# Five small reorderings in an eight-core attention kernel: key weights in two loads, logits by pairs, head outputs together, values ahead of key sums, one block on GpSimd

## The edit

The key weights of each half are stored and loaded as two blocks of two channel tiles (256 KB each, not one of 512 KB), and `absorbed` waits for each block. The first logit tile multiplies the high and the low context by channel tiles 0 and 1 before it comes to 2 and 3. In `weighted_last` the output of channel tile 0 moves behind the last-but-one channel tile, beside that of tile 1. In the tail three of four value tiles, not two, are projected ahead of the key sums; VectorE scales the query block before it takes the key sums; and the last of the four quadrants of `q_t` is written by GpSimd.

```diff
@@ -138,7 +138,7 @@
 
         at[0] = cr_at
         wq_sb = place("wq_sb", [P, KT, KT, P])
-        wkt_sb = place("wkt_sb", [P, KT, D])
+        wkt_sb = place("wkt_sb", [P, HALVES, 2, MPH, D // 2])
 
         at[0] = ct_at
         w_sb = {n: place(n + "_sb", [P, KT, D]) for n in TAIL_WEIGHTS}
@@ -268,8 +268,8 @@
             def query_weights(m):
                 sp.dma_start(wq_sb[:, m, :, :], wq[m]).then_inc(in_wq[m], 16)
 
-            def key_weights(h):
-                sp.dma_start(wkt_sb[:, h * MPH:(h + 1) * MPH, :], wkt[h]).then_inc(in_wkt[h], 16)
+            def key_weights(h, part):
+                sp.dma_start(wkt_sb[:, h, part, :, :], wkt[h, part]).then_inc(in_wkt[2 * h + part], 16)
 
             def context_t(i):
                 a, b = CT_LOADS[i]
@@ -277,13 +277,15 @@
 
             query_weights(0)
             query_weights(1)
-            key_weights(0)
+            key_weights(0, 0)
+            key_weights(0, 1)
             for i in range(3):
                 context_t(i)
             query_weights(2)
             query_weights(3)
             context_t(3)
-            key_weights(1)
+            key_weights(1, 0)
+            key_weights(1, 1)
             for i in range(4, len(CT_LOADS)):
                 context_t(i)
             sp.dma_start(const[:, :, :], consts).then_inc(S["in_const"], 16)
@@ -371,14 +373,15 @@
 
             def absorbed(h):
 
-                pe.wait_ge(in_wkt[h], 16)
                 if h:
                     pe.wait_ge(S["qp_lo_set"], 2)
                 pe.wait_ge(S["q_set"], (h + 1) * MPH)
                 for kt in range(KT):
+                    if kt % 2 == 0:
+                        pe.wait_ge(in_wkt[2 * h + kt // 2], 16)
                     for i in range(MPH):
                         m = h * MPH + i
-                        last = pe.matmul(ps[:, 4 + kt, i * GC:(i + 1) * GC], wkt_sb[:, m, kt * P:kt * P + P],
+                        last = pe.matmul(ps[:, 4 + kt, i * GC:(i + 1) * GC], wkt_sb[:, h, kt // 2, i, kt % 2 * P:kt % 2 * P + P],
                                          q_blk[:, m, :, :].rearrange("p j t -> p (j t)"), start=True, stop=True)
                         if i == MPH - 1 and kt % 2:
                             last.then_inc(S["qp_mm"], 1)
@@ -399,14 +402,15 @@
                 if h == 0 and t in part_of:
                     pe.wait_ge(S["ct_hi_set"], part_of[t])
                 o, c = ps[:, n % 2, 0:HC], slice(h * HC, h * HC + HC)
-                for kt in range(KT):
-                    if t == 0 and kt % 2 == 0:
-                        pe.wait_ge(S["qp_hi_set"], 2 * h + kt // 2 + 1)
-                    pe.matmul(o, ct_hi[:, t, kt, :], qp_hi[:, kt, c], start=kt == 0, stop=False)
-                if h == 0 and t in part_of:
-                    pe.wait_ge(S["ct_lo_set"], part_of[t])
-                for kt in range(KT):
-                    pe.matmul(o, ct_lo[:, t, kt, :], qp_hi[:, kt, c], start=False, stop=False)
+                for ins in ((0, 1), (2, 3)) if h == t == 0 else (range(KT),):
+                    if t == 0:
+                        pe.wait_ge(S["qp_hi_set"], 2 * h + (2 if ins[-1] == KT - 1 else 1))
+                    for kt in ins:
+                        pe.matmul(o, ct_hi[:, t, kt, :], qp_hi[:, kt, c], start=kt == 0, stop=False)
+                    if h == 0 and t in part_of:
+                        pe.wait_ge(S["ct_lo_set"], part_of[t])
+                    for kt in ins:
+                        pe.matmul(o, ct_lo[:, t, kt, :], qp_hi[:, kt, c], start=False, stop=False)
                 for kt in range(KT):
                     if t == 0 and kt % 2 == 0:
                         pe.wait_ge(S["qp_lo_set"], 2 * h + kt // 2 + 1)
@@ -502,8 +506,10 @@
                         pe.matmul(o, cr_hi[:, t, d], lo, start=False, stop=False)
                         last = pe.matmul(o, cr_lo[:, t, d], hi, start=False, stop=i == 1)
                     last.then_inc(S["pv_last"], 1)
-                    if dt:
-                        head_output(1, dt - 1)
+                    if dt == KT - 2:
+                        head_output(1, 0)
+                        head_output(1, 1)
+                head_output(1, KT - 2)
                 head_output(1, KT - 1)
 
             def output_half(h):
@@ -609,12 +615,12 @@
             last.then_inc(S["spread_mm"], 1)
             pe.wait_ge(in_w["w_v"], 16)
             pe.wait_ge(S["pad_set"], 1)
-            project(4, w_sb["w_v"], cen, range(2))
+            project(4, w_sb["w_v"], cen, range(3))
 
             pe.wait_ge(S["ek_exp"], 1)
             pe.matmul(ps[:, 7, 0:KT * TQ], const[:, C_GROUP, :], ek[:, :, :].rearrange("p m t -> p (m t)"),
                       start=True, stop=True).then_inc(S["ksum_mm"], 1)
-            project(4, w_sb["w_v"], cen, range(2, KT)).then_inc(S["proj_v"], 1)
+            project(4, w_sb["w_v"], cen, range(3, KT)).then_inc(S["proj_v"], 1)
             stay_busy(4, 6)
 
             pe.wait_ge(S["v_rows_t"], HPT)
@@ -629,7 +635,8 @@
 
             pe.wait_ge(S["rows_zero"], 2)
             pe.wait_ge(S["k_rows"], HPT)
-            pe.wait_ge(S["q_rows"], HPT)
+            pe.wait_ge(S["q_rows"], HPT - 1)
+            pe.wait_ge(S["q_last"], 1)
             for g in range(NG):
                 last = pe.matmul(ps[:, 2 + g // 2, g % 2 * GW:(g % 2 + 1) * GW], k_flat[:, g * P:(g + 1) * P],
                                  q_flat[:, g * GW:(g + 1) * GW], start=True, stop=True)
@@ -1158,17 +1165,18 @@
                               ALU.subtract).then_inc(S["eq_sub"], 1)
             dve.wait_ge(S["eq_exp"], TB // HD)
             link(dve.tensor_reduce(q_mx[:, :, :].rearrange("p m b -> p (m b)"), q_rows, AX_X, ALU.add))
-            q_whole = mark(dve.reciprocal(q_over[:, :, :], q_mx[:, :, :]))
+            link(dve.reciprocal(q_over[:, :, :], q_mx[:, :, :]))
+            q_share = mark(dve.tensor_tensor(q_rows, q_rows, over(q_over[:, :, :].rearrange("p m b -> p (m b)"), HD), ALU.mult))
             dve.wait_ge(S["ksum_mm"], 1)
             dve.wait_ge(S["ek_sub"], 1)
             link(dve.tensor_reduce(km[:, 1, 0:TQ], over_tiles(7), AX_X, ALU.add))
             dve.reciprocal(r_k[:, :], km[:, 1, 0:TQ]).then_inc(S["r_k_set"], 1)
-            dve.wait_ge(S["dve_chain"], q_whole)
-            link(dve.tensor_tensor(q_rows, q_rows, over(q_over[:, :, :].rearrange("p m b -> p (m b)"), HD), ALU.mult))
-            link(dve.transpose(eq[:, :, :], q_tr[:, :, :]))
+            dve.wait_ge(S["dve_chain"], q_share)
+            dve.transpose(eq[:, :, :], q_tr[:, :, :]).then_inc(S["eq_set"], 1)
             dve.wait_ge(S["r_k_set"], 2)
+            dve.wait_ge(S["eq_set"], 1)
             dve.wait_ge(S["rows_zero"], 2)
-            for j in range(HPT):
+            for j in range(HPT - 1):
                 o = slice(HD * j, HD * (j + 1))
                 dve.tensor_tensor(q_t[0:HD, :, j * KT:(j + 1) * KT], eq[o, :, 0:TQ].rearrange("p m t -> p t m"), over(r_k[o, :], KT),
                                   ALU.mult).then_inc(S["q_rows"], 1)
@@ -1339,6 +1347,11 @@
             pool.tensor_tensor(ek[:, :, :], ek[:, :, :], tiles_over(rstd_row[:, 0:TQ], KT), ALU.mult).then_inc(S["ek_sub"], 1)
             pool.wait_ge(S["r_k_set"], 1)
             pool.tensor_tensor(r_k[:, :], r_k[:, :], rstd_row[:, 0:TQ], ALU.mult).then_inc(S["r_k_set"], 1)
+            pool.wait_ge(S["r_k_set"], 2)
+            pool.wait_ge(S["eq_set"], 1)
+            o = slice(HD * (HPT - 1), HD * HPT)
+            pool.tensor_tensor(q_t[0:HD, :, (HPT - 1) * KT:HPT * KT], eq[o, :, 0:TQ].rearrange("p m t -> p t m"),
+                               over(r_k[o, :], KT), ALU.mult).then_inc(S["q_last"], 1)
 
 
 def kernel(**inputs):
@@ -1362,7 +1375,7 @@
         "bv": np.broadcast_to(a["L0_xattn_bv"], (P, D)),
         "consts": np.stack(consts, 1).astype(np.float32),
         "wq": a["L0_xattn_Wq"].reshape(KT, P, KT, P).transpose(2, 1, 0, 3),
-        "wkt": tiles(a["L0_xattn_Wk"].T).reshape(P, HALVES, MPH, D).transpose(1, 0, 2, 3),
+        "wkt": tiles(a["L0_xattn_Wk"].T).reshape(P, HALVES, MPH, 2, D // 2).transpose(1, 3, 0, 2, 4),
     }
     later = {
         "wv": tiles(a["L0_xattn_Wv"]), "wo": tiles(a["L0_xattn_Wo"]),
```

More of the change, by code:

```diff
@@ L227, in perceiver @@
             "res_half wo_sum wo_mean x1_set cen_split mix_split relu_split proj_q proj_k proj_v km_set spread_mm "
-            "ek_sub ek_exp eq_sub eq_exp ksum_mm k_rows q_rows rows_zero k_top r_k_set v_rows_t vt_mm v_copied g_mm g_set "
+            "ek_sub ek_exp eq_sub eq_exp ksum_mm k_rows q_rows q_last eq_set rows_zero k_top r_k_set v_rows_t vt_mm v_copied g_mm g_set "
             "g_last_set share_set h_mean h_added h_mm o_last_set x2_set r_mixed mix_k k_mm r_mm "
@@ L233, in perceiver @@
         in_wq = [sem(f"in_wq{m}") for m in range(KT)]
-        in_wkt = [sem(f"in_wkt{h}") for h in range(HALVES)]
+        in_wkt = [sem(f"in_wkt{i}") for i in range(2 * HALVES)]
         in_w = {n: sem("in_" + n) for n in TAIL_WEIGHTS + LAST_WEIGHTS}
```

## What the kernel has to compute

```python
def reference(x, ctx_1024, ...):
    x = x + _L0_xattn_ref(_layernorm(x), ctx_1024, ctx_1024, Wq, bq, Wk, bk, Wv, bv, Wo, bo)
    x = x + _L0_attn_ref(_layernorm(x), W_Q, W_K, W_V)
    x = x + _L0_ffn_ref(_layernorm(x), W_r, W_k, W_v, mu_r, mu_k)
    return x

# _L0_xattn_ref
    logits = jnp.einsum('bhqd,bhkd->bhqk', qh, kh) / np.sqrt(D_HEAD)
    out = jnp.einsum('bhqk,bhkd->bhqd', softmax(logits), vh)
    return out.transpose(0, 2, 1, 3).reshape(Bq, Qlen, D) @ Wo + bo
# _L0_attn_ref, per token: H heads of hd channels
    sK = softmax(jnp.swapaxes(K, -1, -2), axis=-1)
    tran_V = jnp.einsum('bldh,blhe->blde', sK, V)
    out = jnp.einsum('blhd,blde->blhe', softmax(Q, axis=-1), tran_V)
```

## The kernel as it stood

| | before |
|---|---|
| time, median of 3 runs | 153.03 us (152.23 to 153.5) |
| the profiled execution's own time | 151.73 us |
| its span on the slowest core | 149.9 us (the cores: 148.2 to 149.9) |
| TensorE (PE) busy | 141.8 us, 95% of the span |
| VectorE (DVE), ScalarE (ACT), GpSimd (POOL) busy | 118.0, 82.0, 14.7 us |
| shares of the chain that ended last | PE 82%, DVE 7%, DMA 5%, issue 2%, ACT 2% |
| granted TensorE clock, all eight cores | 0.993 to 1.000 of full speed |
| mean of one 128x264 matmul on line 443 | 289 ns |

### One profiled run, no edit

One profiled execution on the slowest core, in us unless ns is written; L12 is line 12 of the kernel. 1 busy time (PEld: TensorE's weight loads), 2 busy tenths in 40 slices (PEclk: granted clock), 3 DMA queues, 4 the chain that ended last, 5 costly groups with the idle time before them and its releaser, 6 DMA issues.

```text
span 149.9 us, 3103 instructions; the slowest of 8 cores (148.2 to 149.9 us)
## 1 busy us (share of the span) xinstructions
PE 141.8 (95%) x1276; PEld 138.0 (92%) x1276; DVE 118.0 (79%) x222; ACT 82.0 (55%) x141; POOL 14.7 (10%) x33
## 2 busy tenths in 40 slices
PE   7999999999999999999999999999999889888980
PEld 7889999999999999999999999999999789765980
DVE  0367095988799999794899999999799488769881
ACT  3176447876685687724657762652934604745400
POOL 4200000000000000020000020596000101200000
PEclk9999999999999999999999999999999999999999
DMA  6899999998000000089999100715253000000000
GB/s 87 233 299 339 333 326 343 330 330 317 15 7 0 0 0 4 0 225 298 257 321 313 59 0 4 236 44 173 111 168 111 0 7 0 4 0 0 0 4 18
DMA packets 4189, 19.93 MB, mean 133 GB/s; under 512 B 720, under 2 KB 848, under 8 KB 2256
## 3 DMA queue, kind: packets, MB, share of 16 engines
q1 hardware_dynamic: 4176, 19.74, 42.6%
HBM read 19.68 MB, written 0.07 MB: 132 GB/s over the span
## 4 chain that ended last, share of the span: by engine, by line
PE 82%; DVE 7%; DMA 5%; issue 2%; ACT 2%; SPq 1%; DVEq 0%
PE ps L405 11%; PE ps L409 10%; PE ps L413 10%; PE ps L443 10%; PE ps L449 10%; PE ps L444 10%; DMA wkt_sb<-in_wkt 5%; PE ps L333 4%; PE ps L487 3%; PE ps L381 3%; PE ps L524 2%; PE ps L357 1%; PE ps L345 1%; PE ps L533 1%; ACT v_t L820 1%
## 5 line engine op out<-in xcount | busy, mean ns | idle before, releaser
L443 PE MATMUL ps<-p_hi,cr_hi 128*128 128x264 f32 x120 | 31.0, 289 | 0.0
L444 PE MATMUL ps<-p_hi,cr_lo 128*128 128x264 f32 x120 | 30.4, 284 | 0.0
L444 PEld LDWEIGHTS ps<-p_hi,cr_lo 128*128 128x128 f32 x120 | 22.7, 189 | 0.0
L443 PEld LDWEIGHTS ps<-p_hi,cr_hi 128*128 128x128 f32 x120 | 22.6, 188 | 0.0
L405 PE MATMUL ps<-qp_hi,ct_hi 128*128 128x264 f32 x128 | 21.7, 290 | 0.0
L409 PE MATMUL ps<-qp_hi,ct_lo 128*128 128x264 f32 x128 | 20.9, 285 | 0.0
L413 PE MATMUL ps<-qp_lo,ct_hi 128*128 128x264 f32 x128 | 20.8, 284 | 0.0
L449 PE MATMUL ps<-p_lo,cr_hi 128*128 128x264 f32 x120 | 19.5, 285 | 0.0
L707 ACT ACTIVATE sc<-ps 128x264 f32<-128x264 f32 x32 | 12.4, 390 | 12.2 <-PE ps L413 11.2
L405 PEld LDWEIGHTS ps<-qp_hi,ct_hi 128*128 128x128 f32 x128 | 17.8, 188 | 0.3 <-ACT qp_hi L701 0.2
L409 PEld LDWEIGHTS ps<-qp_hi,ct_lo 128*128 128x128 f32 x128 | 17.7, 188 | 0.0
(11 more groups left out here) (207 smaller groups left out, 239.4 us busy)
## 6 DMA issues: line engine op xcount, KB each, us to landing
cr_raw<-in_ctx_r SPq DMA_DIRECT2D x4, 1024.0 KB, 24.5
ct_raw<-in_ctx_t SPq DMA_DIRECT2D x3, 1024.0 KB, 14.9
wq_sb<-in_wq SPq DMA_DIRECT2D x4, 256.0 KB, 6.6
wkt_sb<-in_wkt SPq DMA_DIRECT2D x2, 512.0 KB, 9.4
w_q_sb<-in_w_q SPq DMA_DIRECT2D x1, 1024.0 KB, 5.9
w_k_sb<-in_w_k SPq DMA_DIRECT2D x1, 1024.0 KB, 9.9
wv_sb<-in_wv SPq DMA_DIRECT2D x1, 1024.0 KB, 13.1
wo_sb<-in_wo SPq DMA_DIRECT2D x1, 1024.0 KB, 16.3
```

The lines of the kernel that those rows point to most:

```text
L443: pe.matmul(o, cr_hi[:, t, d], hi, start=t == 0, stop=False)
L444: pe.matmul(o, cr_lo[:, t, d], hi, start=False, stop=False)
```

## Measured

Change in run time: -0.72%.

Side by side with the kernel before, the changed kernel took 151.64 us (median of 12 runs) against 152.73 us (12 runs): a ratio of 0.9928, with a 95% interval of 0.9903 to 0.9953. The profiled execution of before (151.73 us) was quicker than every one of its 12 timed runs here (152.1 us at the least), so the two profiled spans, 149.9 and 150.0 us, do not show the gain. Stages have to be compared.

The account below looks back on a forecast made before the run. TensorE was taken to bound the long middle, unchanged, with short dependent steps setting the end in the tail. Gains of 0.1 + 0.1 + 0.4 = 0.6 us took 153.03 to 152.4 us, range 151.5 to 153.4.

Parts of the forecast that it names:

- Tail: In the tail, a third value tile fills the key sums' 0.38 us wait; values finish about 0.4 us earlier and ScalarE follows.
- Queries must not become the limit: In the tail, earlier scaling and one query block (0.39 us) leaving VectorE should offset key sums coming some 0.3 us later.
- Head outputs together: Pairing the head outputs removes one switch between operand kinds on TensorE (0.37 us against a mean of 0.289 us): 0.1 us.
- Start: In the first 20 us, half loads free 0.15 us and pairs 0.22 us; the fifth logit tile's wait leaves some 0.1 us.
- Rival, about 153.6 us: Strongest way to end slower: smaller packets delay the context load half a us, GpSimd's late block eats the tail's gain.

## Looking back

### Why the prediction was right, and where it was not

The main cause of the measured outcome is the tail: from the first key projection to the last write of the result it takes 24.91 to 24.94 us on the eight cores and not 25.40 to 25.41 us, and with the tail's edits alone it takes 24.90 to 24.92 us. With 0.06 us at the head outputs that makes 0.55 us, 0.4% of the time. The first comparison gave 0.72% (0.47 to 0.97%), a second one of the same kernel 0.40% (0.23 to 0.58%). What the first shows beyond 0.55 us is not explained by any stage in the traces. In all eleven kernels the mean core took 87.64 to 87.73 us from the end of the head to the head outputs; what differs from core to core, by a microsecond and more, is the end of the head (23.30 to 24.97 us) and the stretch behind the last write of the result (1.99 to 3.28 us).

- **Forecast 152.4 us, 0.6 us faster, within 1%.** Measured 151.64 us and 152.73 us before: 1.1 us faster, and 0.6 us in the repeat. The direction and the main source were right. The time came out 0.8 us below the forecast, of which 0.3 us is that the kernel before itself measured 152.73 us here and not 153.03 us. That the stages' 0.55 us lie so close to the 0.6 us is in part luck: the tail gave more than its term, the other two less.
- **Tail, forecast 0.4 us: 0.49 us.** The forecast took the 0.38 us that the key sums waited for the exponentials. The product also regained its overlap with the matmul ahead of it: without the wait it started 0.16 us before that one's modelled end, so the value projections ended 0.6 us earlier relative to the stage. ScalarE could use 0.49 us of that, since its key copies now end just before its value copies start, 0.03 us apart. The forecast had ScalarE's idle time of 0.51 us ahead of the value copies, but not that ScalarE becomes the limit once it is used up.
- **Queries must not become the limit: right, but for half of the reason.** With the value tile moved alone the tail took 25.14 us, because VectorE's last query quadrant then released the products. Scaling the queries ahead of the key sums gave the other 0.23 us. The quadrant on GpSimd, to which the forecast gave a part in this, was worth nothing: with all four on VectorE the tail took 24.91 us as well, since they end 0.18 us before the products start, with TensorE busy up to there.
- **Head outputs together, forecast 0.1 us: 0.06 us.** One switch between operand kinds less, as forecast; the row that the term came from gave 0.37 - 0.289 = 0.08 us, rounded up.
- **Start, forecast 0.37 us of which 0.1 us stays: the 0.1 us is not shown.** The first logit tile did become 0.23 us shorter, and the first key product started 0.33 us earlier on the mean core with two loads. The forecast's reason why little would stay holds: on all 88 cores the fifth logit tile's product with the low context started 0.05 us after the low part of context tiles 4 and 5 was written, or 0.36 us after the modelled end of TensorE's work ahead of that tile, whichever was later. With both edits that low part set the time on most cores: on 21 of 24 the second half's key bias, the end of the head, started 4.38 to 4.48 us after it was written, the least distance that occurs, against 16 of 32 cores with neither. TensorE's work ahead of the tile ended 0.24 us earlier on the mean with both (19.17 and 19.41 us). Had the low part come as on the 32 cores with neither edit, 0.15 us of this would have stayed, by an estimate from their rows. It came 0.18 us later (19.66 and 19.47 us), and the key bias started at 24.08 and 24.10 us. In the times neither edit shows: without the two loads the whole change gave a ratio of 0.9946, without the pairs 0.9955, with both 0.9960. So the runs neither bear this term out nor rule it out; 0.1 us is less than they resolve.
- **Rival, about 153.6 us: smaller packets delay the context load by half a us, and GpSimd ends last.** The low part of tiles 4 and 5 came 0.1 us later on the mean with two loads (19.54 against 19.44 us), which is within what cores differ by; with the two loads but not the pairs it came at 19.38 us, so no run shows that the two loads delay it. The other half of that rival, GpSimd ending after VectorE, did not occur: its quadrant ended 0.56 us before VectorE's third.

One thing stays open. The head's two edits alone measured 0.9966 (0.9945 to 0.9988) on one chip, an interval without 1, though the head ended at the same time in their trace (23.92 us in both) and apart they gave 0.9987 and 1.0026 on another chip. A trace holds one execution of eight cores; whether the two loads gain time by sparing late starts is not settled.

### What to carry to other kernels

Where an engine waits on the chain and work of its own stands behind the wait, put that work ahead of it, and then look at who consumes the delayed result: here half of the gain was only kept because VectorE's query scaling moved too. A wait saved early is worth only what the next load lets through: here TensorE came 0.24 us earlier to the fifth logit tile and the low context was there no earlier. Look for the next gate before counting the gain. With differences of 0.3% and a metric of the slowest of eight cores, a stage that repeats within 0.06 us on every core tells more than a dozen timed runs.

### What the runs showed of the hardware

The same load of 512 KB, issued 2.10 to 2.13 us into the span on all 48 cores of the kernels with one load, landed between 7.70 and 9.98 us. The first key product was released by it on 28 of these cores; five of them started 0.15 us after the queries were ready, as the other 20 cores did, the rest up to 1.60 us after. With two loads it was released by them on 1 of 40, 1.23 us after.

GpSimd took 0.62 us for one quadrant of 32 x 132 elements, VectorE 1.23 / 3 = 0.41 us for one of its three: GpSimd took 1.5 times as long. The Trainium skill, "GPSIMD Engine Reference", section "4.1 Engine selection", puts elementwise work with two inputs on VectorE because GpSimd is about twice as slow; the trace agrees in direction, with a smaller factor for these small tiles.
